# Reordering ScalarE's table load, denominators, exponentials and the second maxima transpose in a fused encoder kernel

## The diff under test

At the end of a body ScalarE loads its table of exponentials ahead of the landmark copy of scores, and computes the attention denominators ahead of the copy of the transposed choices (bodies 1 to 4; in others no landmark copy stands there). The transpose of the second half of the maxima stands behind the projection of the values on TensorE, and its scaling behind the copy of the values on VectorE (all bodies). In bodies 2 to 5 ScalarE's penalty and count copies go from tick 0 to tick 1, the exponential of the pair's second image from tick 4 to tick 3, its denominators on VectorE from tick 5 to tick 4, and the first image's denominators on VectorE from between the two low parts to behind the second copy of sums.

```diff
--- before.py
+++ after.py
@@ -983,11 +983,10 @@
                 if ffn:
                     second(c, e - 1, 3, 0)
                     second(c, e - 1, 3, 1)
-                if nxt:
-                    maxima_by_row(c, e + 1, 1)
                 landmarks(c, e, 15)
                 if nxt:
                     project_v(c, e + 1)
+                    maxima_by_row(c, e + 1, 1)
                 large_b1(c, e)
                 landmarks(c, e, 16)
 
@@ -1107,12 +1106,13 @@
                 if lm and a is not None:
                     if t == 0:
                         lm_exp(c, 2 * a)
+                    elif t == 1:
                         lm_pen(c, 2 * a + 1)
                     elif t == 3:
                         lm_probs_main(c, 2 * a)
+                        lm_exp(c, 2 * a + 1)
                     elif t == 4:
                         lm_probs_rest(c, 2 * a)
-                        lm_exp(c, 2 * a + 1)
                     elif t == 5:
                         lm_context(c, 2 * a)
                     elif t == 6:
@@ -1218,12 +1218,12 @@
                 if ffn:
                     act.wait_ge(second_done, c.by(E) + e)
                     A(halves(z[:, :]), pBu, ACT.Gelu, bias=ef(e - 1, "bf2")).then_inc(z_ready, 1)
-                landmarks(c, e, 15)
                 if ffn:
                     act.preload_act_table_set(LN_EXP)
+                landmarks(c, e, 15)
+                if att:
+                    denominators(c, e)
                 landmarks(c, e, 16)
-                if att:
-                    denominators(c, e)
                 if e == E - 1 and c.unit(1):
                     act.wait_ge(class_counts_ready, c.u + 2)
                     A(lncount[:, 1, :], lncount[:, 0, :], ACT.Ln).then_inc(lncount_ready, 1)
@@ -1529,7 +1529,7 @@
                 if lm and a is not None:
                     if t == 2:
                         lm_scores_of_chosen(c, 2 * a + 1)
-                    elif t == 5:
+                    elif t == 4:
                         lm_denominators(c, 2 * a + 1)
                 if lm and p is not None:
                     if t == 9:
@@ -1637,8 +1637,6 @@
                 landmarks(c, e, 0)
                 if nxt:
                     low_k(c, e + 1)
-                if c.unit(1) and after_pair(e) is not None:
-                    lm_denominators(c, 2 * after_pair(e))
                 if nxt:
                     low_q(c, e + 1)
                 if att:
@@ -1648,6 +1646,8 @@
                     residual1(c, e - 1)
                 if att:
                     sums(c, e, 1)
+                if c.unit(1) and after_pair(e) is not None:
+                    lm_denominators(c, 2 * after_pair(e))
                 if ffn:
                     square1(c, e - 1)
                 if att:
@@ -1685,12 +1685,12 @@
                     landmarks(c, e, t)
                 if nxt:
                     half_maxima(c, e + 1, 7)
-                    shifts(c, e + 1, 1)
                 if ffn:
                     residual2(c, e - 1)
                 landmarks(c, e, 15)
                 if nxt:
                     values(c, e + 1)
+                    shifts(c, e + 1, 1)
                 landmarks(c, e, 16)
                 if att:
                     attended(c, e)
```

More of the change, by code:

```diff
@@ L1220, in body @@
                     A(halves(z[:, :]), pBu, ACT.Gelu, bias=ef(e - 1, "bf2")).then_inc(z_ready, 1)
-                landmarks(c, e, 15)
                 if ffn:
                     act.preload_act_table_set(LN_EXP)
-                landmarks(c, e, 16)
+                landmarks(c, e, 15)
                 if att:
                     denominators(c, e)
+                landmarks(c, e, 16)
                 if e == E - 1 and c.unit(1):
```

## The computation

```python
h = h + _L0_attn_ref(_layernorm(h))        # tokens -> landmark attention
h = h + _L0_ffn_ref(_layernorm(h))         # 8 experts, gated, top 2
# landmark attention
centroids = k_seg.mean(axis=3)             # 64 segments
route = einsum('bhnd,bhmd->bhnm', q, centroids) * scale
_, topk_idx = top_k(route, 4)
attn = softmax(einsum('bhnd,bhnkd->bhnk', q, sel_k) * scale)
out = einsum('bhnk,bhnkd->bhnd', attn, sel_v)
# one expert
attn = softmax(einsum('bhqd,bhkd->bhqk', q * scale, k))
ctx = einsum('bhqk,bhkd->bhqd', attn, v) @ Wo.T + bo
x = _layernorm(x + ctx)
h = gelu(gelu(x @ W1.T + bf1) @ W2.T + bf2)
return _layernorm(x + h)
```

## The kernel as it stood

| what | us |
|---|---|
| median of 3 runs (lowest to highest) | 2698.62 (2695.64 to 2708.23) |
| the profiled execution: its time, its span | 2701.39, 2699.3 |
| TensorE matmul busy | 2308.1 (86%) |
| TensorE weight load busy | 1754.5 (65%) |
| VectorE busy | 1530.9 (57%) |
| ScalarE busy | 1409.3 (52%) |
| GpSimd busy | 407.1 (15%) |
| chain that ended last: TensorE, issue, VectorE, ScalarE | 56%, 14%, 10%, 7% |
| queries' rows (qs from qd), issue to landing, median | 2.6 |

### Profiler output for the unedited kernel

How to read it: one execution, slowest core, us unless ns; L and a number is a source line. 1 busy time by engine, 2 the same in 40 slices (tenths; PEclk the granted TensorE clock), 3 DMA queues, 4 the chain that set the end, 5 groups by cost and what they waited for, 6 DMA issues and landing times.

```text
span 2699.3 us, 63198 instructions
## 1 busy us (share of the span) xinstructions
PE 2308.1 (86%) x24320; PEld 1754.5 (65%) x24320; DVE 1530.9 (57%) x4076; ACT 1409.3 (52%) x2393; POOL 407.1 (15%) x332
## 2 busy tenths in 40 slices
PE   2756888998889888998889988998889988888986
PEld 2634666676667666676667666676667766666664
DVE  4133566555665566555665556655665656655562
ACT  0021355655565556645565556555655555655664
POOL 0021022101220022001210122101121112200111
PEclk9856899999999999999999999999999999999998
DMA  3201332344234433344334343344333433334432
GB/s 101 82 1 53 107 110 82 121 128 136 84 109 138 124 99 108 112 124 129 105 92 127 112 127 104 106 123 137 93 96 107 136 92 103 96 110 133 137 118 58
DMA packets 189927, 287.49 MB, mean 107 GB/s; under 512 B 30232, under 2 KB 133720, under 8 KB 189256
## 3 DMA queue, kind: packets, MB, share of 16 engines
q1 hardware_dynamic: 189624, 283.33, 34.7%
HBM read 202.78 MB, written 80.44 MB: 105 GB/s over the span
## 4 chain that ended last, share of the span: by engine, by line
PE 56%; issue 14%; DVE 10%; ACT 7%; POOL 3%; DMA 1%; SPq 1%; DVEq 0%; ACTq 0%; POOLq 0%
PE pB L628 8%; PE pA L624 8%; PE pS L547 5%; PE pL L644 5%; PE pB L497 5%; PE pA L497 4%; PE pA L502 4%; PE pC L582 3%; PE pL L673 3%; PE pS L569 2%; DVE routed L1454 2%; PE pL L666 2%; ACT pt L1027 2%; POOL probs L1249 2%; DVE mx L1384 2%
## 5 line engine op out<-in xcount | busy, mean ns | idle before, releaser
L1384 DVE TENSOR_REDUCE mx<-pS 70x4 f32<-70x280 f32 x1024 | 410.0, 440 | 191.2 <-PE pS L547 184.0
L1027 ACT ACTIVATE pt<-pS,lncount 70x560 f32<-70x560 f32 x512 | 368.7, 720 | 209.4 <-PE pS L569 199.8
L1027 ACT ACTIVATE g<-pA,bf1c 128x280 f32<-128x280 f32 x512 | 245.7, 492 | 441.9 <-PE pA L624 441.1
L628 PE MATMUL pB<-g,effn 128*128 128x280 f32 x1024 | 352.4, 436 | 4.8 <-ACT g L1027 2.8
L1396 DVE COPY cxd<-pC 128x140 f32<-128x140 f32 x512 | 153.5, 300 | 314.5 <-PE pC L582 313.4
L624 PE MATMUL pA<-y,effn 128*128 128x280 f32 x1024 | 320.6, 405 | 1.2 <-DVE y L1416 1.0
L547 PEld LDWEIGHTS pS<-ks,qs 127*70 127x70 f16 x4096 | 207.1, 115 | 98.3 <-DVE mx L1384 35.7
L547 PE MATMUL pS<-ks,qs 127*70 127x70 f16 x4096 | 248.0, 202 | 20.7 <-DVE mx L1384 9.3
L569 PE MATMUL pS<-qs,ks 128*70 128x140 f16 x2048 | 215.5, 227 | 41.9 <-ACT pt L1027 32.8
L569 PEld LDWEIGHTS pS<-qs,ks 128*70 128x70 f16 x2048 | 162.1, 112 | 126.3 <-ACT pt L1027 64.5
L582 PE MATMUL pC<-pt,vtok 128*32 128x70 f32 x8192 | 232.2, 231 | 9.0 <-DVE cxd L1396 8.1
(11 more groups left out here) (201 smaller groups left out, 3891.9 us busy)
## 6 DMA issues: line engine op xcount, KB each, us to landing
patches<-x_in SPq DMA_DIRECT2D x48, 784.0 KB, 5.9
sumsd<-cxd SPq DMA_DIRECT2D x64, 560.0 KB, 2.9
effn<-effn_in SPq DMA_DIRECT2D x64, 514.0 KB, 3.8
ks<-kd SPq DMA_DIRECT2D x384, 70.0 KB, 2.5
qs<-qd SPq DMA_DIRECT2D x384, 70.0 KB, 2.6
kd<-kh SPq DMA_DIRECT2D x128, 140.0 KB, 2.0
qd<-qh SPq DMA_DIRECT2D x128, 140.0 KB, 1.9
cx<-sumsd SPq DMA_DIRECT2D x64, 280.0 KB
```

The lines of the kernel that those rows point to most:

```text
L628: last = mm(pB[:, hf, 0:HC], ef(f, "w2", k * D, (k + 1) * D), halves(g[:, k, :])[:, hf], start=(k == 0), stop=(k == FCH - 1), skip_group_c ...
L1027: return nc.scalar.activation(out_, in_, f, **kw)
L1384: V.tensor_reduce(mx[:, b // 4, 4 * hf:4 * hf + 4, b % 4], pS[0:NT, hf, 0:HC].rearrange("p (h t) -> p h t", h=4), AX, ALU.max)\
```

## Expected

TensorE, busy 86% of the span, was taken to bound the kernel, so only its waits could be given back. The terms 31 + 14 + 10 - 19 = 36 us gave 2662 us, 8 in 10 between 2632 and 2692.

## Timing with the edit

The edit cost 1.0% of the run time.

| kernel | median us (lowest to highest, runs) | ratio to before, 95% interval |
|---|---|---|
| before | 2704.07 (2695.64 to 2708.23, 5) | |
| changed | 2730.28 (2724.06 to 2736.44, 5) | 1.010 (1.0077 to 1.0124) |

The change made the kernel about 1% slower, where 36 us of gain were forecast. The profiled execution of the changed kernel has a span of 2728.2 us, 28.9 us over that of before.

The account below looks back on a forecast made before the run.

Parts of the forecast that it names:

- the second image's probabilities: Transposes on TensorE waiting for GpSimd's normalisation, 52.2 us in all: an earlier exponential and denominators give 60% back, 31 us.
- the transpose of the maxima: It stops TensorE 0.45 us in each of 64 bodies, 29 us; behind the values half is gained, 14 us.
- the keys' low part: Output projection's wait for it, 32.8 us: the table load fills ScalarE's idle 1.07 us; 23 us possible, 10 taken.
- the first image's denominators, later on VectorE: Behind the second copy of sums, some 1.5 us later: their transposes may wait 0.5 us in 32 bodies, 16 us.
- The 3 us: Small waits elsewhere, counted against the gain beside the 16 us at the first image's transposes.
- The way to slower that was forecast and set aside: Second shift leaves SyncE's queue some 3 us later, holding up the stacked queries before the maxima; slower given 0.06.
- the 2.5 us: Slack at the maxima: stacked queries land at about 1376, the maxima begin at 1378.54.
- The price that was named for it: If the delay eats the slack and 1 us more in each of 64 bodies, less 36 us: about 2727 us.

## Review

### Why the prediction was wrong

The main cause: moving the second half of the maxima behind the values delays SyncE's in-order queue, so that three loads (the largest 514 KB) go out directly ahead of the stores of keys and queries. These land 4.4 us after issue instead of 2.0, the stacks built from them come late, and TensorE waits 56.4 us for them at the score maxima instead of 5.0. With that one part undone the kernel took 2675.60 us (0.9888 of before), with it alone in the kernel before 2740.59 us (1.0135), and with the whole change but none of the loads between the second shift and the stores 2650.43 us (0.9799). With every compute engine as before and only the loads held back until right ahead of the stores, it took 2739.64 us (1.0117). Whether the loads hurt more by the 1.4 us that they take to issue or by the longer landing of what follows them was not tried apart.

- **Forecast: the second image's probabilities, whose transposes waited for GpSimd, give 31 us of 52.2.** Right in kind, too small. In each of the 28 bodies that finish a landmark pair TensorE had waited 1.25 us for the second image, 35.1 us in all, and all of it is gone; with the first image's denominators put back, 14.1 of the 52.2 us are left, all in the landmark work ahead of the first body, so this term gave 38.1 us. In the changed kernel these transposes wait 25.9 us in all, 26.3 less than before and close to the forecast, but only because new waits for the first image stand in the same sum.
- **Forecast: the transpose of the maxima, behind the projection of the values, gives 14 us.** Right in size: its waits for VectorE were 13.2 us in all and are gone. But this part of the change is also the one that does the harm.
- **Forecast: the keys' low part gives 10 us of 32.8.** Too little: 22.2 us came back. ScalarE starts the table load without waiting for the landmark scores, and the 1.07 us that it stood still ahead of their copy are gone; that this alone brought the keys' low part forward was not tried.
- **Forecast: the first image's denominators, later on VectorE, cost 16 us at the transposes of its probabilities (0.5 us in 32 bodies) and 3 us elsewhere.** The first part was near: 0.49 to 0.66 us in 22 bodies, 11.7 us. The 3 us were mis-sized: TensorE waits 24.0 us instead of 1.9 for VectorE's copy of the centred values, 22.1 us more. With the denominators put back both were gone, but the time stayed at 2726.16 us, since TensorE then waited 72.2 us for the stacked queries.
- **The way to slower that was forecast and set aside: the second half of the maxima leaves SyncE's queue some 3 us later, but the stacked queries still land 2.5 us ahead of the maxima.** This is the step that failed. It was seen, and given a chance of 0.06, by two numbers that do not hold. The delay was counted as issue time only, with the landing as before. In the very body that the 2.5 us were read in, the stacks of queries ended their issue 5.06 us later (1378.42 instead of 1373.36): the last store of keys went out 1.54 us later, and behind the loads the stacks of keys followed it after 5.91 us instead of 2.30. TensorE waited 1.43 us there. And the 2.5 us stood for all 64 bodies, while the last unit's are shorter and had almost nothing to spare. In one of its steps before the change the last of the stacks of queries went out at 2557.9 and landed within 2.8 us, by about 2560.7, and the maxima began at 2560.91; in two other steps of that unit TensorE already waited for them, 1.91 and 0.43 us. The last unit's eight steps went from 232.13 to 258.73 us, which is 26.6 of the 28.9 us lost. In the middle units, the landmark bodies gained 4.71 us a unit (195.97 to 191.26) and the three other steps gave 4.90 us back.
- **The price that was named for it, 2727 us**, came out close to 2730 by luck: it was to be 1 us in each of 64 bodies, and was over 3 us in six of the last unit's eight steps and in some steps of the units before. The 36 us of gains that it was set against were near for the same kind of reason: the four terms above measure 38.1 + 13.2 + 22.2 - 33.8 = 39.7 us, gains of 73.5 us where 55 were forecast and a cost of 33.8 where 19 were.

With the loads out of the way the same compute order ran at 2650.43 us, 56 us under before (2706.35 in that session); the loads moved alone in the kernel before gave 9 us of that (2696.23 against 2705.29). If the two add up, the other 47 us are the compute order's, so the forecast of 36 us was no overestimate of what TensorE's waits had to give.

The Trainium skill, "DMA: Bandwidth & Descriptors", section "Queues, rings and completion order", says that on each DMA engine the descriptors of one issuing queue are consumed in ring order. The traces fit that: the same 140 KB stores took 2.0 us in the median where the loads had gone out some time ahead of them, and 4.4 us right behind the three loads, on the one queue that SyncE issues on. No run here tells this order from a mere sharing of the DMA engines between loads and stores.

### What to carry to other kernels

An order on a compute engine is also an order on the DMA queue that waits for it: before moving an operation whose result a DMA takes, list what that queue issues next, and which of it is short and awaited. Put large loads that nobody waits for yet ahead of such a wait, or behind the awaited stores, and not between. Look in the trace of before for a step where the order has already slipped: here one of 34.66 us, among others of about 28, showed what the change would do. And read slack in the shortest body, not in a typical one: a gain in the long bodies can be real while the short ones pay for it.

### What the runs showed of the hardware

A wait of TensorE can cost more than its length. Windows of the last unit in the changed kernel (window; us, then busy us and instructions of PE, PEld, DVE, ACT, POOL; then granted clock, DMA share, GB/s):

```profile
2576.00:2581.20 5.20, 0.04 (x4) 0.00 (x0) 0.30 (x1) 1.64 (x3) 0.91 (x1) 0.75 0.54 151
2581.20:2585.00 3.80, 3.43 (x22) 2.57 (x23) 1.61 (x4) 0.00 (x0) 0.00 (x0) 0.50 0.32 97
2585.00:2590.00 5.00, 5.00 (x48) 4.13 (x47) 3.67 (x9) 1.98 (x4) 1.37 (x1) 0.96 0.25 95
```

After 5 us of standing still the granted clock is 0.50, the level of 1.2 GHz, for 3.8 us, before it is back near 1.00 (2.4 GHz). In that stretch a pair of the second layer's matmuls spans 1.28 us, later 0.72. Over the whole run the mean granted clock went from 0.963 to 0.951, and the 19.2 us of extra busy time are mostly of this kind: the same 24320 matmuls ran, and those of the feed-forward network took 447 and 413 ns in the mean instead of 436 and 405, which is 18.0 us over their 2048. With the second half of the maxima put back alone they took 435 and 405 ns again.

VectorE can stand behind GpSimd inside an operation. The minimum of two 112x355 tensors, in landmark work, took 541 ns in the mean before and 1112 ns in the changed kernel, 540 ns again with the first image's denominators alone put back. One of them, in the changed kernel's timeline, with GpSimd's operations:

```profile
1368.05 1.17 POOL L1249 TENSOR_TENSOR probs<-probs,rden 112x355 f32<-112x355 f32 x1 [9.29 <-DVE rden L1478]
...
1368.71 2.13 DVE L1463 TENSOR_TENSOR probs<-pen,lms 112x355 f32<-112x355 f32 x1
1369.18 1.27 POOL L1255 TENSOR_TENSOR qxf<-const,qf 128x560 f32<-128x560 f32 x1
```

It lasts until 0.39 us after GpSimd's second operation has ended. Before, the same minimum began at 1368.69 and took 0.52 us, and GpSimd's two operations had begun at 1365.94 and 1366.68. The denominators behind the second copy of sums moved GpSimd's two multiplications onto it, and VectorE's copy of the centred values behind it began at 1371.88 instead of 1370.24; this is where the 24.0 us come from. The Trainium skill, "SBUF — State Buffer", section "SBUF: two separate sides", says that VectorE (in an operation with two inputs in SBUF, as here) and GpSimd take a shared pair of ports as an exclusive lock for a whole instruction. The trace agrees as far as it goes: 2.13 us beside GpSimd, 0.52 us without. The minimum outlasted both of GpSimd's operations, though the second began 0.47 us after it; how the two engines pass the ports between them is not shown.
